# A windowed-attention layer with a channel-mixing FFN: zero stores to a DRAM buffer moved behind the first input load, and split over four semaphores

### What is the reference?

```python
x = x + attn(layernorm(x))       # [2, 8192, 1024] f32
x = x + ffn(layernorm(x))
# attn: 16 heads, a window of 64 tokens, disp 16 wide, val 64 wide per head
disp, val = x @ W_disp, x @ W_val
strain = disp_win - disp[:, :, :, None, :]              # 64 neighbours per token
bond   = gelu(strain @ W_strain + rel_emb @ W_pos) @ W_bond
damage = sigmoid(gelu(strain @ W_dmg + b_dmg) @ W_dmg_out + b_dmg_out)
w = softmax(where(cmask, bond - 10 * damage, -inf))
out = einsum('bntd,bntde->bnte', w, val_win) @ W_cproj
# ffn: xr, xk are mixes of x and its predecessor token
out = sigmoid(xr @ W_r) * (square(relu(xk @ W_k)) @ W_v)
```

### Which lines change?

The zero stores are emitted after block 1's load instead of before it. Each head's large store (2176 rows) is split into two (1024 and 1152 rows), and the stores of a head go round over four semaphores instead of one. The waits for all zero stores that stood before block 1's layernorm and block 2's load are gone; one now stands before the first pair subtraction of chunk 0. The later waits (stores of the exponentials, read back) name all four semaphores.

```diff
-    z1 = s_zero[:, 0:2176]
-    for h in range(NH):
-        off = h * EB_H
-        P.emit("sync", (... out=AP(d_eb.ap().tensor, off, [[1, 192]]), in_=s_zero[0:1, 0:192])))(),
-            waits={"sv": sv_memsets} if h == 0 else None, inc="dz", amt=16)
-        d2 = AP(d_eb.ap().tensor, off + 192 + 64, [[192, 2176], [1, 128]])
-        P.emit("sync", (... out=d2, in_=z1)))(),
-               inc="dz", amt=16)
-    dz_all = P.now("dz")
...
     P.emit("sync", lambda e: e.dma_start(out=s_xt[1][64:128, :], in_=d_xs[0:64, :]),
            inc="dx", amt=16)
     xdma = {1: {"dx": P.now("dx")}}
 
+    DZ_SEMS = ("dz", "de", "de2", "de3")
+    z1h = [s_zero[:, 0:1024], s_zero[:, 1024:2176]]
+    for h in range(NH):
+        off = h * EB_H
+        P.emit("sync", (... out=AP(d_eb.ap().tensor, off, [[1, 192]]), in_=s_zero[0:1, 0:192])))(),
+            waits={"sv": sv_memsets} if h == 0 else None, inc=DZ_SEMS[h % 4], amt=16)
+        for hf in range(2):
+            d2 = AP(d_eb.ap().tensor, off + 192 + 64 + hf * 1024 * 192, [[192, 1024 + hf * 128], [1, 128]])
+            P.emit("sync", (... out=d2, in_=z1h[hf])))(),
+                   inc=DZ_SEMS[(h + 1 + hf) % 4], amt=16)
+    dz_all = {s: P.now(s) for s in DZ_SEMS}
...
-            wl = {"sv": ln_done.get(b - 2, 0), "dz": dz_all if b == 2 else 0}
+            wl = {"sv": ln_done.get(b - 2, 0)}
...
-        ws = merge_w({"sv": max(sv_memsets, sv_x1ms), "dz": dz_all if b == 1 else 0}, xdma[b])
+        ws = merge_w({"sv": max(sv_memsets, sv_x1ms)}, xdma[b])
...
                     if jgl == 0 and pi == 0 and k == 0:
                         wv["ss"] = max(wv.get("ss", 0), dSD_evac[min(tb_hi, NTB - 1)])
+                        if ci == 0:
+                            wv = merge_w(wv, dz_all)
```

More of the change, by code:

```diff
@@ L152, in build_nc @@
     sv_memsets = P.now("sv")
-    z1 = s_zero[:, 0:2176]
-    for h in range(NH):
-        off = h * EB_H
-        P.emit("sync", (lambda off=off: (lambda e: e.dma_start(
-            out=AP(d_eb.ap().tensor, off, [[1, 192]]), in_=s_zero[0:1, 0:192])))(),
-            waits={"sv": sv_memsets} if h == 0 else None, inc="dz", amt=16)
-        d2 = AP(d_eb.ap().tensor, off + 192 + 64, [[192, 2176], [1, 128]])
-        P.emit("sync", (lambda d2=d2, z1=z1: (lambda e: e.dma_start(out=d2, in_=z1)))(),
-               inc="dz", amt=16)
-    dz_all = P.now("dz")
     P.emit("tensor", lambda e: e.matmul(PS[0][0:16, 0:64], s_wpos[:, :], s_relT[:, :], start=True, stop=True),
@@ L234, in build_nc @@
     xdma = {1: {"dx": P.now("dx")}}
+    DZ_SEMS = ("dz", "de", "de2", "de3")
+    z1h = [s_zero[:, 0:1024], s_zero[:, 1024:2176]]
+    for h in range(NH):
+        off = h * EB_H
+        P.emit("sync", (lambda off=off: (lambda e: e.dma_start(
+            out=AP(d_eb.ap().tensor, off, [[1, 192]]), in_=s_zero[0:1, 0:192])))(),
+            waits={"sv": sv_memsets} if h == 0 else None, inc=DZ_SEMS[h % 4], amt=16)
+        for hf in range(2):
+            d2 = AP(d_eb.ap().tensor, off + 192 + 64 + hf * 1024 * 192, [[192, 1024 + hf * 128], [1, 128]])
+            P.emit("sync", (lambda d2=d2, hf=hf: (lambda e: e.dma_start(out=d2, in_=z1h[hf])))(),
+                   inc=DZ_SEMS[(h + 1 + hf) % 4], amt=16)
+    dz_all = {s: P.now(s) for s in DZ_SEMS}
     def merge_w(base, extra):
@@ L514, in emit_chunk @@
             P.emit("sync", (lambda dstp=dstp, srcp=srcp: (lambda e: e.dma_start(out=dstp, in_=srcp)))(),
-                   waits={"sv": cd_ss, "dz": dz_all} if hG == 0 else None,
+                   waits=merge_w({"sv": cd_ss}, dz_all) if hG == 0 else None,
                    inc=DE_SEMS[hG % 4], amt=16)
@@ L581, in emit_readback @@
         ci_hi = chunk_of_col(min(128 * b + 127, COLS - 1))
-        wvr = merge_w({"dz": dz_all, "sv": p4_init,
-                       "st": wbt_consumed.get(b - 1, 0)}, dump_cnt[ci_hi])
+        wvr = merge_w(merge_w({"sv": p4_init,
+                       "st": wbt_consumed.get(b - 1, 0)}, dump_cnt[ci_hi]), dz_all)
         off = (128 * (b - 1) + 1) * EB_PITCH
```

### What did one profiled run look like?

One profiled execution on the slowest core, in us unless ns is written; L12 is line 12 of the kernel. 1 busy time (PEld: TensorE's weight loads), 2 busy tenths in 40 slices (PEclk: granted clock), 3 DMA queues, 4 the chain that ended last, 5 costly groups with the idle time before them and its releaser, 6 DMA issues.

```text
span 3226.7 us, 21862 instructions; the slowest of 8 cores (3220.9 to 3226.7 us)
## 1 busy us (share of the span) xinstructions
PE 1690.5 (52%) x4568; PEld 468.4 (15%) x4568; DVE 831.4 (26%) x2474; ACT 1101.1 (34%) x1500; POOL 17.3 (1%) x32
## 2 busy tenths in 40 slices
PE   0055545535554445435555545554555466767776
PEld 0011111101111111111111112111212111111111
DVE  0012223253223433342222231111223242232101
ACT  0024556446554555724434423334111010111010
POOL 0000000000000000000000000000000000000000
PEclk9999555556565656655555655555555555555555
DMA  8310000010000100031101011011121101101001
GB/s 133 99 29 10 10 10 20 4 20 10 16 5 13 20 10 10 4 62 30 33 27 28 26 38 36 26 33 36 40 62 56 40 13 46 33 20 39 30 23 46
DMA packets 134678, 100.43 MB, mean 31 GB/s; under 512 B 111120, under 2 KB 112288, under 8 KB 134560
## 3 DMA queue, kind: packets, MB, share of 16 engines
q1 hardware_dynamic: 125152, 78.88, 9.1%
q0 software_dynamic: 9408, 20.15, 3.2%
HBM read 74.86 MB, written 35.40 MB: 34 GB/s over the span
## 4 chain that ended last, share of the span: by engine, by line
PE 42%; ACT 25%; issue 20%; DVE 8%; DMA 5%; DVEq 0%; ACTq 0%; SPq 0%
ACT s_actT L443 11%; ACT s_actT L433 7%; PE ps L698 5%; PE ps L876 5%; PE ps L902 5%; PE ps L930 5%; PE ps L283 5%; DMA Ebuf<-s_zero 4%; PE ps L456 3%; PE ps L622 2%; PE ps L618 2%; DVE s_eh L498 2%; PE ps L304 2%; PE ps L647 2%; PE ps L641 2%
## 5 line engine op out<-in xcount | busy, mean ns | idle before, releaser
L456 PE MATMUL ps<-s_actT,s_bd 128*32 128x512 bf16 (+1 forms) x1280 | 459.1, 506 | 627.0 <-ACT s_actT L443 450.9
L443 ACT ACTIVATE s_actT<-s_argT,s_pcols 128x512 bf16<-128x512 bf16 (+1 forms) x640 | 369.2, 647 | 43.3 <-DVE s_argT L422 31.1
L422 DVE TENSOR_TENSOR s_argT<-s_dD 128x512 bf16<-128x512 bf16 (+1 forms) x640 | 203.7, 381 | 395.6 <-ACT s_actT L433 232.8
L433 ACT ACTIVATE s_actT<-s_argT,s_bdmgc 128x2048 bf16<-128x2048 bf16 x128 | 256.5, 2004 | 61.7 <-DVE s_argT L422 50.5
L456 PEld LDWEIGHTS ps<-s_actT,s_bd 128*32 128x32 bf16 x1280 | 125.7, 119 | 935.5 <-issue 921.9
L422 DVE TENSOR_TENSOR s_argT<-s_dS 128x512 bf16<-128x512 bf16 (+1 forms) x640 | 203.5, 381 | 223.8 <-ACT s_actT L443 159.6
L930 PE MATMUL ps<-s_wval,s_kact 128*128 128x512 bf16 x256 | 149.5, 584 | 60.2 <-DVE s_x2r L939 23.8
L876 PE MATMUL ps<-s_xk,s_wkT 128*128 128x512 bf16 x256 | 149.5, 584 | 58.4 <-DVE s_xk L862 20.3
L698 PE MATMUL ps<-s_wcp,s_atok 128*128 128x512 bf16 x272 | 152.0, 559 | 49.5 <-ACT s_atok L671 10.0
L283 PE MATMUL ps<-s_wval,s_lnfm 128*128 128x512 bf16 x272 | 145.6, 535 | 49.0 <-ACT s_lnfm L272 9.3
L902 PE MATMUL ps<-s_wrT,s_xr 128*128 128x512 bf16 x256 | 149.5, 584 | 38.2
(11 more groups left out here) (110 smaller groups left out, 1295.8 us busy)
## 6 DMA issues: line engine op xcount, KB each, us to landing
s_wbt<-Ebuf SPq DMA_DIRECT2D x68, 191.0 KB, 3.3
Ebuf<-s_zero SPq DMA_DIRECT2D x16, 544.0 KB
X2buf<-s_xrel SPq DMA_DIRECT2D x17, 512.0 KB, 2.6
s_x<-X2buf POOLq DMA_DIRECT2D x17, 512.0 KB, 4.0
s_xt<-xs SPq DMA_DIRECT2D x33, 256.0 KB, 4.1
s_xrel<-xs SPq DMA_DIRECT2D x33, 256.0 KB, 4.2
s_x2r<-X2buf SPq DMA_DIRECT2D x16, 512.0 KB, 3.7
out<-s_x2r SPq DMA_DIRECT2D x16, 512.0 KB, 2.6
```

Of the source, the lines that this page charges most:

```text
L422: (lambda e: e.tensor_sub(s_arg[slot][:, 0:W], srcT[:, srcOff + c0 - 63 + j: srcOff + c0 - 63 + j + W], srcT[:, srcOff + c0: srcOff + c0 + ...
L433: P.emit("scalar", (lambda half=half: (lambda e: e.activation(out=s_actT[:, 2048 * half:2048 * half + 2048], in_=s_argT[:, 2048 * half:204 ...
L443: P.emit("scalar", (lambda slot=slot, W=W, bias=bias: (lambda e: e.activation(out=s_act[slot][:, 0:W], in_=s_arg[slot][:, 0:W], func=AF.Ge ...
L456: (lambda e: e.matmul(PS[bank][32 * q:32 * q + 32, 0:W], s_bd32[:, pi * 128 + v * 32: pi * 128 + v * 32 + 32], s_act[slot][:, 0:W], start= ...
```

### What were the times without the change?

| | before |
|---|---|
| time, median of 2 (lowest to highest) | 3229.0 us (3228.41 to 3229.6) |
| profiled execution: time, span | 3228.29 us, 3226.7 us |
| spans of the eight cores | 3220.9 to 3226.7 us |
| busy share: TensorE, VectorE, ScalarE | 52%, 26%, 34% |
| chain that ended last: zero stores to Ebuf | 4% |
| sync queue's waits for zero stores, 0 to 200 us | 127.3 us, 32 times, longest 35.8 us |

### Faster or slower?

The edit saved 0.9% of the run time.

The changed kernel takes 3199.39 us (median of 7; 3197.82 to 3204.4), the kernel before, timed beside it, 3229.08 us (median of 6; 3226.97 to 3232.75). The ratio is 0.991, 95% interval 0.9898 to 0.9922: 29.7 us, or 0.9%, faster. That lies within 2%, inside the range of 3164 to 3214 us, and 9.4 us above the predicted 3190 us.

The account below looks back on a forecast made before the run. The sync queue's serial zero stores were taken as the bound: thirteen heads at 4.5 us, 58 us against 72, and block 1's work inside the stall bring block 2's s_lnfm 39 us earlier; 3229 - 39 = 3190 us, range 3164 to 3214.

Parts of the forecast that it names:

- the chain of stores bounds this stretch: Until 160 us: the sync queue's serial zero stores, not an engine, hold up block 1's load; 5.5 us a head.
- about 4.5 us a head with no deep pipeline: Zero stores after 83 us: each head's first half waits for the last head's second half; thirteen heads take 58 us, against 72.
- the halves travel together: Zero stores: the large store becomes two that travel together, one of two changes behind 4.5 instead of 5.5 us a head.
- the short row no longer stands alone: Zero stores: the short row, 1.09 us a head before, no longer stands alone; the other change behind 4.5 us a head.
- the heads done while the weights load: Start of the zero stores: three heads done at 83 us as before, contention until then left as it is, thirteen heads remaining.
- 137 forecast: End of the zero stores: the last stores are issued at about 137 us.
- the 7 assumed: Block 2's load behind all stores: last stores issued at about 137 us, its x landed at about 144 us.
- the 9 us from landing to block 2's s_lnfm: Block 2's layernorm, transposes and eviction: about 9 us, taken from block 1.
- forecast at 153 us: Block 2's s_lnfm written at about 153 us against 192 us, 39 us earlier; the rest up to the pair stage moves along.
- The way it could have ended slower: Start of kernel: value weights pushed out, TensorE's clock falls earlier; all 39 us lost and 30 more, 3259 us; chance 0.02 slower.

### Why was the prediction right, and where its sum was short?

**Main cause.** The kernel is 29.7 us faster (3229.08 to 3199.39 us) because the first 160 us, in which the engines waited for one serial chain of zero stores on the sync queue, became shorter in two ways, and all work behind moved with them. One way is the order. With block 1's load put ahead of the stores, the waits moved with it, and the stores as they were, the kernel took 3214.84 us against 3228.33 us: block 1's load, layernorm and most of its matmuls ran inside the stall. The other is the chain itself. With the stores split over four semaphores at their old place the kernel took 3214.0 us: a head (the zero stores of one attention head, a short row and 544 KB) took 4.43 us instead of 5.5 us. Alone, the order gave 13.5 us and the chain 14.3 us. The start of the pair stage moved from 274.23 to 244.56 us, 29.7 us, the same as the time.

**What bounds it: right, and shown.** The prediction said that the chain of stores bounds this stretch, not an engine, and that each head's first half still waits for the last head's second half, about 4.5 us a head with no deep pipeline. It was 4.46 us. With the same stores on semaphores that let about four large ones be under way, a head took 2.73 us, the DMA share rose from 0.47 to between 0.91 and 0.97, and the kernel took 3174.24 us. These waits thus still cost the changed kernel 25.2 us.

**Why a head is shorter: half right.** The prediction gave two reasons, that the halves travel together and that the short row no longer stands alone. Only the second counts, so 4.5 us was right with one reason too many. With the large stores whole and only the rows on a second semaphore, in the new order, a head took 4.45 us and the kernel 3199.56 us, no different from the change. The row had cost 1.03 to 1.08 us of waiting in each head of the kernel with the new order and the old stores (5.58 us a head). The Trainium skill, on the page "DMA: Bandwidth & Descriptors", in the section "Rules for kernel authors", says of two transfers to disjoint partition halves that they share the same engines and serialize, so that splitting doesn't pay. The halves here are not partition halves but two column ranges of the same 128 partitions, so the rule does not name this case; what was measured is in line with it: 4.46 us a head split, 4.45 us whole.

**The first term that was mis-sized: the heads done while the weights load.** The prediction took over from the kernel before that three heads are done at 83 us, and left the contention with the weights at that. In the changed kernel two heads were done at 84.08 us, and 14 were left instead of 13. With the new order and the old stores it was the same two heads, at 84.24 us; with the split stores at their old place it was three, at 83.72 us; so the order did it. It starts the stores at 21.4 us instead of 13.35 us. In the kernel before, the first head had landed at 21.6 us, just as the weights filled the DMA engines (share 1.07 to 1.09 from 21 us on); now no head gets through before that. That this is why one head fewer is done is inferred from these times. Most of the later start is not the load but a wait for VectorE. The sync queue of the changed kernel (start, duration in us, engine, line, operation):

```profile
12.57 0.33 SPq L140 DMA_DIRECT2D s_muk<-mu_k  x1
19.34 0.33 SPq L218 DMA_DIRECT2D VALbuf<-s_vstage  x1
```

The store of s_vstage, which stands just ahead of block 1's load and now ahead of the zero stores too, waited 6.4 us until VectorE had cleared that tile. One head more, with the two before it done 1.1 us later than the forecast's three, put the last pair of halves at 142.08 us against 137 forecast; from there to the start of block 2's layernorm, just behind the landing of its x, it was 8.3 us (150.41 - 142.08) against the 7 assumed.

**The second: the 9 us from landing to block 2's s_lnfm were 11.9 us.** The prediction took this from block 1, which had nothing in its way (9.0 us, of which a table load on ScalarE, not repeated for block 2, was 1.28 us). Block 2 had: ScalarE executes in program order, its square for block 2 stood ahead of block 1's evictions and waited for block 2's x, 109.4 us idle, so that TensorE did the rest of block 1 first. With block 2's layernorm emitted behind them the same path took 8.1 us, and the pair stage started 3.1 us earlier. The Trainium skill says on "PSUM — Partial Sum Buffer", section "Engine vs sequencer instructions", that ScalarE's queue is strict FIFO; this trace agrees, with the evictions at 153.79 us for matmuls done by 56.3 us.

The terms add up to the miss. Block 2's s_lnfm was forecast at 153 us and came at 162.3 us: 5.1 us in the stores, 1.3 us in the landing and 2.9 us behind it, 9.3 us; the time missed by 9.4 us (3199.39 against 3190). All three belong to the new order: with it and the old stores there were the same two heads at 84 us, 8.2 us from the last large store at 157.88 us to block 2's layernorm at 166.08 us, and 11.9 us from there to its s_lnfm at 177.99 us.

**The way it could have ended slower did not occur.** The prediction feared that the value weights would be pushed out and that TensorE's clock would fall earlier. The value weights took 23.2 us from issue to landing, against 23.8 us before. TensorE's clock fell in the same 10 us as before, counted from the pair stage, where the dense work starts. These windows (stretch, length, busy by engine, granted clock, DMA share, GB/s) are, first of the changed kernel and then of the kernel before, the third to the fifth stretch of 10 us after its start:

```profile
264.60:274.60 10.00, 5.01 (x12) 1.29 (x12) 7.88 (x23) 8.73 (x5) 0.00 (x0) 1.00 0.00 0
274.60:284.60 10.00, 4.45 (x17) 1.54 (x16) 2.23 (x8) 5.32 (x8) 0.00 (x0) 0.69 0.00 1
284.60:294.60 10.00, 7.34 (x16) 1.50 (x14) 4.99 (x15) 6.50 (x11) 0.00 (x0) 0.50 0.00 0
```

```profile
294.20:304.20 10.00, 4.92 (x12) 1.25 (x12) 7.88 (x23) 8.64 (x5) 0.00 (x0) 1.00 0.00 0
304.20:314.20 10.00, 3.97 (x16) 1.51 (x16) 2.74 (x9) 5.47 (x8) 0.00 (x0) 0.82 0.00 1
314.20:324.20 10.00, 7.33 (x16) 1.49 (x14) 4.58 (x13) 6.47 (x11) 0.00 (x0) 0.50 0.00 0
```

The granted clock left 1.00 (2.4 GHz) between 30 and 40 us after the start of the pair stage in both, 30 us apart in absolute time, and was 0.50 (1.2 GHz) in the stretch behind. So the stretch at full clock moved along with the pair stage. It ended a little earlier in it (0.69 against 0.82 in the stretch of the fall). From the start of the pair stage to the end the changed kernel took 1.3 us more; whether the clock is the reason is not shown.

### What carries over to other kernels?

When an in-order queue waits for each small DMA before it issues the next large one, count what each wait costs and ask which DMAs are really under way together; several semaphores help only as far as their rotation lets the next head start. Here a row's own semaphore was worth as much as four semaphores and split stores, and a rotation that let about four large stores be under way was worth 25.2 us more. When a load is moved ahead, follow each engine's program order behind it: what is early there still waits behind the first instruction that needs the next load. Look also at what the moved load itself waits for, since an in-order queue passes that wait on to all behind it (6.4 us here). No run put block 2's load ahead of the zero stores as well, though nothing in block 1's or 2's work needs them any more; that is the next thing to try.

### What was not expected of the hardware?

While the weights loaded (DMA share 1.08), the chained stores crawled: in the changed kernel the pair that was issued from 21.93 us on had landed only at 62.8 us and the next at 84.0 us, against 4.46 us a head afterwards. With the stores started 8 us later, one head fewer was done at 84 us. And where the DMA engines were full, the issuing itself became slow. Two halves took 1.23 us of the sync queue in the changed kernel behind 84 us, at a share of 0.47, and 5.42 us at 21.93 us, when the weights came in. With more stores under way they took 1.86 us at 114.99 us, at a share of 0.9 and more, and one issue in the stretch of the weights took 14.05 us. More semaphores take the wait for the store before out of the queue, but part of it comes back in the issue.
